# Fourteen matmuls on zeros between the first experts and the end of the second attention are left out

### What does this kernel compute?

```
x = x + attention_a(layernorm(x))   # groups of 32, 16 heads of 16, half the heads shifted by 16
x = x + experts(layernorm(x))       # 8 experts, silu(gate) * up, down; router weights
x = x + attention_b(layernorm(x))   # window of 64 plus 16 meta tokens, rope, 16 q heads on 4 kv heads
x = x + experts(layernorm(x))       # the same experts again
```

### What was edited?

`pe_spin_p` and its four calls go, and so does the `spin` of 6 behind the last down product of the first experts. `pe_spin_p(u)` also waited for `pT_saved`; that wait stands in `pe_transpose_p(u)` as well. The spins at the start and in the first attention stay.

```diff
-    def pe_spin_p(self, u):
-        if u >= 1:
-            self.nc.tensor.wait_ge(self.pT_saved, u)
-        spin(self.nc.tensor, self.keep, self.pT_ps[:, 0:512], 2)
...
                 for u in range(END - 2, END):
                     e1.pe_down(u)
-                spin(pe, keep, pT[:, 0:512], 6)
                 proj.pe_transpose_x(LATE_A)
                 at.pe_transpose_q(3)
                 at.pe_scores(1)
 
                 pe.wait_ge(f.x_added, END)
                 proj.pe_project(LATE_A)
-                at.pe_spin_p(0)
                 at.pe_transpose_p(0)
                 proj.pe_transpose_x(LATE_B)
                 at.pe_scores(2)
-                at.pe_spin_p(1)
                 proj.pe_project(LATE_B)
                 at.pe_scores(3)
...
                 at.pe_output(0, 1)
-                at.pe_spin_p(2)
                 at.pe_scores(5)
                 at.pe_transpose_p(2)
                 at.pe_transpose_q(6)
                 proj.pe_transpose_k(LATE_B)
                 at.pe_weigh_values(2)
-                at.pe_spin_p(3)
                 at.pe_scores(6)
```

### Where does the old version spend its time?

One profiled execution on the slowest core, in us unless ns is written; L12 is line 12 of the kernel. 1 busy time (PEld: TensorE's weight loads), 2 busy tenths in 40 slices (PEclk: granted clock), 3 DMA queues, 4 the chain that ended last, 5 costly groups with the idle time before them and its releaser, 6 DMA issues. The chain is left out here.

```text
span 271.4 us, 7248 instructions; the slowest of 8 cores (267.7 to 271.4 us)
## 1 busy us (share of the span) xinstructions
PE 253.4 (93%) x2864; PEld 219.8 (81%) x2864; DVE 180.6 (67%) x455; ACT 117.1 (43%) x279; POOL 82.0 (30%) x125
## 2 busy tenths in 40 slices
PE   8799986997999999999999889999999999999993
PEld 3366654796999999998899556767899999999992
DVE  3627566468768657787664888978388657756653
ACT  3245440623344643343347647674633343333330
POOL 0503764060454750011364189836201000000000
PEclk9999999599999999999999999999999999999999
DMA  6992544015000020000003000100000000100001
GB/s 151 279 321 82 149 131 81 5 52 166 0 2 1 2 58 29 2 0 4 1 3 77 0 0 12 50 5 0 2 4 0 0 4 0 34 7 2 0 5 39
DMA packets 8730, 11.93 MB, mean 44 GB/s; under 512 B 1446, under 2 KB 4823, under 8 KB 8696
## 3 DMA queue, kind: packets, MB, share of 16 engines
q1 hardware_dynamic: 7932, 11.24, 14.5%
q10 hardware_dynamic: 764, 0.23, 0.5%
HBM read 10.00 MB, written 0.52 MB: 39 GB/s over the span
## 5 line engine op out<-in xcount | busy, mean ns | idle before, releaser
L837 ACT CAST f_mid_hi<-f_mid 128x256 fp32r<-128x256 f32 (+1 forms) x64 | 27.0, 423 | 63.2 <-DVE f_mid L847 63.2
L847 DVE TENSOR_TENSOR f_mid<-f_up,f_silu 128x256 f32<-128x256 f32 (+1 forms) x64 | 28.4, 444 | 32.6 <-ACT f_silu L829 22.3
L775 PE MATMUL f_out<-w_hi,f_mid_hi 128*128 128x256 f32 x144 | 41.4, 287 | 3.5 <-DVE f_mid_lo L853 3.3
L867 DVE SCALAR_TENSOR_TENSOR x<-f_out,w_fin,x 128x256 f32<-128x256 f32 x72 | 33.9, 481 | 15.3 <-PE f_out L775 12.9
L731 POOL TENSOR_TENSOR w_lo<-stage,w_hi 128x512 fp32r<-128x512 f32 x24 | 32.4, 1369 | 31.8 <-ACT w_hi L726 31.8
L775 PE MATMUL f_out<-w_lo,f_mid_hi 128*128 128x256 f32 x144 | 40.5, 281 | 0.0
L775 PE MATMUL f_out<-w_hi,f_mid_lo 128*128 128x256 f32 x144 | 40.4, 280 | 0.0
L829 ACT ACTIVATE f_silu<-f_gate 128x256 f32<-128x256 f32 (+1 forms) x64 | 25.6, 400 | 29.8 <-PE f_gate L775 29.7
L775 PEld LDWEIGHTS f_out<-w_hi,f_mid_hi 128*128 128x128 f32 x144 | 27.0, 188 | 4.8 <-issue 2.8
L853 DVE TENSOR_TENSOR f_mid_lo<-f_mid,f_mid_hi 128x256 fp32r<-128x256 f32 (+1 forms) x64 | 28.6, 446 | 1.1
L775 PEld LDWEIGHTS f_out<-w_hi,f_mid_lo 128*128 128x128 f32 x144 | 27.2, 189 | 0.0
(11 more groups left out here) (195 smaller groups left out, 599.7 us busy)
## 6 DMA issues: line engine op xcount, KB each, us to landing
stage<-in_pieces SPq DMA_DIRECT2D x24, 256.0 KB, 6.5
aa_wa<-in_wa SPq DMA_DIRECT2D x1, 768.0 KB, 8.7
out<-x SPq DMA_DIRECT2D x4, 128.0 KB, 1.7
x<-in_x SPq DMA_DIRECT2D x1, 384.0 KB, 4.8
lowA<-in_lowA SPq DMA_DIRECT2D x1, 384.0 KB, 10.7
lowB<-in_lowB SPq DMA_DIRECT2D x1, 384.0 KB, 11.9
pb_w<-in_wb SPq DMA_DIRECT2D x1, 384.0 KB, 3.3
at_vw<-pb_v SPq DMA_DIRECT2D x4, 96.0 KB, 2.2
```

What stands on the lines that cost most here:

```text
L775: ins = pe.matmul(out_ap, a, b, start=(n == 1), stop=(n == 3 * len(pairs)))
L837: act.copy(f.mid_hi[s % MIDS][:, cols], f.mid[s % 2][:, cols]).then_inc(f.hi_done, 1)
L847: dve.tensor_tensor(f.mid[s % 2][:, cols], f.up_ps[s % 2][:, cols], f.silu[s % 2][:, cols], ALU.mult).then_inc(f.mid_done, 1)
L867: ins = dve.scalar_tensor_tensor(xs, f.out_ps[half][:, k, :], w, xs, ALU.mult, ALU.add)
```

### What were the times without the change?

| | |
|---|---|
| median of 3 runs | 273.47 us (272.4 to 274.12) |
| the profiled execution's own time | 273.27 us |
| its span on the slowest core (2) | 271.4 us (cores: 267.7 to 271.4) |
| mean granted TensorE clock by core | 0.985 to 0.999 |
| TensorE busy on core 2 | 253.4 us, 93% of the span |
| VectorE, ScalarE, GpSimd busy | 180.6, 117.1, 82.0 us |
| matmuls of `spin` on core 2 | 31 at 1.0 to 11.3 us, 8 at 38.0 to 46.7 us, 14 at 152.6 to 177.1 us |

### Did it help?

Slower: a run takes 0.53% more time than it did.

The changed kernel takes 275.21 us (median of 20 runs, 273.05 to 276.74), the kernel before 273.75 us in as many runs on the same chips. The ratio of the two is 1.0053, 95% interval 1.0036 to 1.0069: slower by 0.5%, small but clear of zero.

A forecast was written before the change was run, and what follows sets the result against it. The prediction took TensorE and VectorE to pace each other in the second attention. From 273.5 us it took off 0.9 for the pairs and added 1.5 for a clock fall: 274.2 us, range 272.2 to 277.2.

The forecast's parts named there:

- The six fill idle time: Behind the last down product, from 152.59 us: removing the six matmuls saves nothing and lengthens the pause to about 2.6 us.
- Two of the four pairs are in the chain: Second attention, pairs at 172.12 and 176.90 us: each delays the next scores about 0.43 us; removal saves about 0.9 us.
- A pause of 2 us in the first experts felled some cores: Core 0 fell to 0.50 there, core 7 stayed at 1.00; a 2.6 us pause should fell about half the cores.
- A fall costs 1.5 us: On a core that falls, some 3 us of dense work doubles, partly hidden behind VectorE: estimated plus 1.5 us.
- The sum: Whole kernel: 273.5 us less 0.9 for the pairs plus 1.5 for a fall on the slowest core, about 274.2 us.

### Why the prediction came out as it did

The forecast was 274.2 us from a base of 273.5, a loss of 0.7 us; measured were 275.21 us against 273.75 us of the kernel before in the same comparison, a loss of 1.5 us. The main cause of the loss is the granted clock of TensorE. Without the six matmuls on zeros behind the last down product, TensorE stands still for 2.56 us instead of 1.25 us, until VectorE delivers the normalized rows of a late tile. On 5 of 8 cores of the profiled execution the clock fell to 0.50, the 1.2 GHz level, in this pause or behind it. On four of them it stayed there for some 6 us, and the stretch from the first scores of the second attention to the second experts took 44.17 to 44.34 us instead of 42.31 us. Against this stands a gain of 0.82 us from two of the four pairs of matmuls on zeros. With only the six matmuls put back into the changed kernel, all cores took 41.5 us for this stretch at full clock and the kernel ran at 0.9934 (0.9906 to 0.9962) of the time before; with only the six taken out of the kernel before, it ran at 1.0067 (1.0038 to 1.0095). The change as a whole gave 1.0053 (1.0036 to 1.0069).

Point by point:

- *The six fill idle time, and taking them out saves nothing by itself.* Right. TensorE resumes with the transposes of the late tile 5.69 or 5.70 us behind the start of the first scores on every core, with six, three or none of them.
- *Two of the four pairs are in the chain, 0.43 us each, 0.9 us in sum; the first two are free.* Right, slightly too high: a core at full clock gained 0.82 us, and the same when the first two pairs stayed in. VectorE's idle time ahead of the two maxima shrank by 0.42 and 0.44 us.
- *A pause of 2 us in the first experts felled some cores, so one of 2.6 us should fell about half.* Right in kind and near in number: 5 of 8 in the changed kernel, 2 of 8 with the six alone taken out, 7 of 16 together. With 1.90 us (three of the six left in) it was 2 of 8, with 1.25 us none of 24 (the kernel before and the two others that keep the six). That "about half" came so near is partly luck, since it rested on one core that fell and one that did not, after pauses of 1.95 and 1.94 us. That pause in the first experts (1.6 to 2.1 us) is in the profiles of all six kernels, and the clock fell in it or behind it on 14 of 48 cores.
- *A fall costs 1.5 us.* This is the term that was mis-sized. It measured 2.7 to 2.9 us for a full fall (44.17 to 44.34 against 41.49; 45.16 against 42.32) and 1.3 us for a short one. The forecast took some 3 us of dense work to double and half of the loss to hide behind VectorE. The amount of work was right, the hiding was not. The low clock lay over the work from the late projection's transposes to the transposes of the first probabilities: projection 2.92 us instead of 1.56, four q transposes 1.06 instead of 0.60, scores 1.10 instead of 0.66. The matmuls took 2.64 us more; a wait for GpSimd of 0.31 us hid that much of it, but the wait for VectorE behind them grew by 0.39 us, because VectorE had itself been waiting for the projection (1.73 us idle instead of 0.37).
- *The sum, 273.5 - 0.9 + 1.5 = 274.2 us.* The side was right: the change gives back what the pairs cost and pays more for the six. With the measured terms, from the 273.75 us of the same comparison, it is 273.75 - 0.8 + 2.7 = 275.65 us if the slowest core is one that falls fully; measured were 275.21 us. A fall does not always reach the time, for the cores come to this stage up to 5.4 us apart. In the profiled execution core 7 came last, with its first scores at 150.17 us, did not fall and ended at 271.2 us; core 2 came at 147.74, fell fully and ended at 271.4 us. So four full falls went with a time of 273.26 us, below the median of the kernel before.

Why some cores fall and others not, with the same pause to 0.01 us, these runs do not show. What they show is that the fall comes at different moments: on core 1 of the changed kernel the clock was down before the pause had ended, on core 5 only during the projection behind it. The rows of core 5

```profile
154.63 0.66 PE L1335 MATMUL b_s<-at_keys,at_qT 64*128 64x112 f32 x8
155.21 2.84 PE L1014 MATMUL b_wo<-pb_w,pb_xT 128*128 128x384 f32 x4
157.85 1.49 PE L1347 MATMUL b_pT<-ident,at_probs 128*112 128x128 f32 x8
```

have scores at full speed (0.66 us) and a projection at about half (2.84 us). That core lost 1.3 us instead of 2.8. In the Trainium skill, the page "TensorE: Matmul & The Clock Gate", section "Part 1: The HAM clock gate (the "warmup" mystery)", states that the clock is gated by recent activity, with a rhythm of its own that does not restart with the kernel. The different moments of the fall agree with this. Why more cores fell in one profile than in another with the same pause is not settled by one execution each.

### What carries over to other kernels?

Judge matmuls on zeros one place at a time. In this kernel the six in an idle stretch cost nothing and held the clock for the dense work behind it; the two pairs ahead of ready work cost 0.4 us each and held nothing. The two best of the measured versions, at 0.9934 and 0.9948 of the time before with overlapping intervals, keep the six and drop these two pairs; whether the first two pairs, which stand in waits, stay or go makes no measured difference. To price a fall of the clock, read which engines wait for TensorE behind the pause; here VectorE and through it ScalarE did, and nearly the whole lengthening was paid. Then ask whether a core that falls is one of the last to arrive, for only then does the fall reach the time.

### What did the hardware show that was not expected?

- A short pause in the midst of otherwise dense work is enough: the clock fell on 7 of 16 cores with one of 2.56 us, on 2 of 8 with one of 1.90 us, and on 14 of 48 with the one of 1.6 to 2.1 us in the first experts.
- A fall came in two sizes: 2.7 to 2.9 us on six cores of the two kernels with the 2.56 us pause, 1.3 us on one core of them and on both that fell behind 1.90 us, and nothing in between.
- Apart from the clock the stage repeats to 0.03 us from core to core (42.30 to 42.33, 41.49 to 41.50 us), so one profile of eight cores shows a change of 0.8 us that the ratios, with intervals 0.3 to 0.8% wide, show only roughly.
